# The batch loop of a two-layer graph kernel: a fetch hint for its back edge

**Profiler page.** The page is one execution under the profiler, slowest core; times in us unless marked ns, Lnnn a source line. Parts: engine busy times, 40 slices in busy tenths (PEclk is TensorE's granted clock), DMA queues, the critical chain, the costliest instruction groups (busy, mean ns, idle before and its releaser), DMA issues. The chain is left out here.

```text
span 2686.1 us, 57522 instructions
## 1 busy us (share of the span) xinstructions
PE 2363.6 (88%) x21760; PEld 1929.8 (72%) x21760; DVE 1773.7 (66%) x3946; ACT 1421.1 (53%) x2776; POOL 792.2 (29%) x720
## 2 busy tenths in 40 slices
PE   3899879998799987998979989799887998879988
PEld 3668866788667875768857688577876678757786
DVE  5787448864488645885558755587556874568744
ACT  3775237842387424883248723587236762367523
POOL 1320243212432134311342114331153211533015
PEclk9999999999899998999989999899998999989999
DMA  7312232122411224112241211412114131232213
GB/s 247 93 51 95 61 95 67 51 95 60 119 56 37 95 64 117 55 50 84 62 129 53 100 37 48 131 55 102 58 41 124 46 113 57 60 92 64 95 56 85
DMA packets 185513, 214.96 MB, mean 80 GB/s; under 512 B 14025, under 2 KB 151762, under 8 KB 182866
## 3 DMA queue, kind: packets, MB, share of 16 engines
q1 hardware_dynamic: 185170, 210.45, 25.4%
HBM read 150.62 MB, written 31.46 MB: 68 GB/s over the span
## 5 line engine op out<-in xcount | busy, mean ns | idle before, releaser
L1154 DVE CUSTOM_DVE_ANT_0 psum<-psum,bias 128x1024 f32<-128x1024 f32 x512 | 629.4, 1231 | 259.2 <-PE psum L1241 249.5
L1250 PE MATMUL psum<-ident,prob 128*128 128x128 f32 x4096 | 573.2, 284 | 16.4 <-DVE pt L1176 16.4
L1070 ACT ACTIVATE prob<-psum,negmax 128x1024 f32<-128x1024 f32 x512 | 572.2, 1118 | 18.4 <-DVE negmax L1154 18.4
L1250 PEld LDWEIGHTS psum<-ident,prob 128*128 128x128 f32 x4096 | 454.1, 144 | 123.4 <-issue 121.9
L1241 PE MATMUL psum<-late_or_stacks 96*128 96x512 f32 x1024 | 380.1, 455 | 110.1 <-PEq L992 59.8
L1081 ACT ACTIVATE pt<-psum 128x512 f32<-128x512 f32 x640 | 369.4, 597 | 184.8 <-PE psum L1250 184.8
L376 POOL TENSOR_SCALAR bias<-adj_i 128x1024 f32<-128x1024 int32 x65 | 243.9, 3752 | 730.2 <-DVE negmax L1154 545.6
L1263 PE MATMUL psum<-pt,vtok 128*32 128x128 f32 x8192 | 328.4, 279 | 2.7 <-DVE pt L1176 2.5
L433 ACT ACTIVATE tmp<-psum,cols 128x256 f32<-128x256 f32 (+1 forms) x388 | 199.5, 528 | 235.7 <-PE psum L453 118.4
L1263 PEld LDWEIGHTS psum<-pt,vtok 128*32 128x32 f32 x8192 | 193.6, 109 | 179.0 <-issue 173.8
L1176 DVE COPY pt<-psum 128x512 f32<-128x512 f32 x384 | 264.8, 689 | 13.8 <-PE psum L1250 13.8
(11 more groups left out here) (138 smaller groups left out, 4723.6 us busy)
## 6 DMA issues: line engine op xcount, KB each, us to landing
late_or_stacks<-late_weights SPq DMA_DIRECT2D x16, 2560.0 KB, 12.2
adj_i<-in_adj SPq DMA_DIRECT2D x65, 512.0 KB, 4.0
adj_i<-in_adj_t SPq DMA_DIRECT2D x64, 512.0 KB, 4.2
late_or_stacks<-qk_parts SPq DMA_DIRECT2D x216, 128.0 KB, 2.4
late_or_stacks<-q_parts SPq DMA_DIRECT2D x195, 128.0 KB, 2.6
q_parts<-qk_parts SPq DMA_DIRECT2D x34, 512.0 KB, 3.9
xin<-in_x SPq DMA_DIRECT2D x9, 1024.0 KB, 5.2
out_y<-x SPq DMA_DIRECT2D x64, 128.0 KB, 1.7
```

The source lines that it names most:

```text
L1070: act.activation(prob[:, s % 2, :], plan.room(("s", s)), ACT.Exp, bias=negmax[:, s:s + 1], scale=-1.0, accum_out=rowsum[:, s:s + 1]).then_ ...
L1154: dve.tensor_tensor_reduce(plan.room(("s", s)), plan.room(("s", s)), bias[:, t % 2, :], -1.0, BIG, ALU.add, ALU.min, negmax[:, s:s + 1]).t ...
L1250: ins = pe.transpose(plan.room(("t", s, i))[:, k * P:(k + 1) * P], prob[:, s % 2, (4 * i + k) * P:(4 * i + k + 1) * P], ident[:, :])
```

**Timings so far.**

- time, median of 3 runs: 2680.13 us (2679.23 to 2685.22)
- profiled execution's own time: 2687.89 us
- its span in the trace: 2686.1 us
- granted TensorE clock, mean: 0.957
- PE busy: 2363.6 us (88%), 21760 instructions
- DVE busy: 1773.7 us (66%)
- ACT busy: 1421.1 us (53%)
- POOL busy: 792.2 us (29%)
- instruction queue q8: 207 packets, 3.39 MB
- instruction queue q14: 136 packets, 1.11 MB

**Task.**

```python
def layer0(x, adj):                       # x (8,1024,256), adj (8,1024,1024) of 0 and 1
    nx = ln(x, ln1_g, ln1_b)
    q, k, v = heads(nx @ wq + bq), heads(nx @ wk + bk), heads(nx @ wv + bv)   # 8 heads of 32
    bias = where(adj > 0, 0.1 * adj * adj, -inf)
    attn = softmax(q @ k.T / sqrt(32) + bias)
    x1 = x + (merge(attn @ v) @ wo + bo)
    return x1 + gelu(ln(x1, ln2_g, ln2_b) @ w1 + b1) @ w2 + b2

def layer1(adj, hid):
    mask = (adj[None] == [1, 2, 3, 4])
    agg = (mask / (mask.sum(-1) + 1e-8)) @ hid        # transposed neighbours, per label
    out = relu(concat(agg) @ Wd.T + bd)
    r = sigmoid(out @ Wri.T + bri + hid @ Wrh.T + brh)
    z = sigmoid(out @ Wzi.T + bzi + hid @ Wzh.T + bzh)
    n = tanh(out @ Wni.T + bni + r * (hid @ Wnh.T + bnh))
    return ln((1 - z) * n + z * hid) * gamma + beta
```

**Modification.** The loop over batches is built with a hint of its back edge. The helper that builds the loop then puts one instruction at the head of the body for each of the five engines, and ties it to that engine's closing branch. Nothing else is changed.

```diff
         nc.sync.sem_inc(y_out, 16 * TT)
-        with nc.Fori(0, NBATCH) as b:
+        with nc.Fori(0, NBATCH, hint_back_edge=True) as b:
 
             nc.sync.sem_clear(span(batch_sems))
             nc.all_engine_barrier()
```

**Outcome.** The edit saved 0.88% of the run time.

| | before | after |
|---|---|---|
| time, median (four runs each) | 2680.56 us (2679.23 to 2685.22) | 2657.69 us (2655.77 to 2659.94) |
| ratio | | 0.9912, 95% interval 0.9895 to 0.9929 |
| profiled execution's own time | 2687.89 us | 2655.77 us |
| its span | 2686.1 us | 2653.8 us |
| granted TensorE clock, mean | 0.957 | 0.964 |

The account below looks back on a forecast made before the run. The prediction took TensorE as busy most of the time but idle at batch turns; 3.5 us of lateness over seven turns gave 24.5 us to win and a forecast of 2656 us. The text given does not state its range.

Parts of the forecast that it names:

- The main cause: At the batch loop's turn, engines with long bodies reach the opening barrier late, fetching the loop's head after the taken branch.
- The sum: At the loop's opening barrier, the 3.5 us from SyncE's to TensorE's drain, taken for seven turns: 24.5 us.
- What it left standing: At the turn, the rest of TensorE's idle gap belongs to the second layer's end and SyncE's last loads.
- The rival of no effect: At the back edge, thousands of instructions and a branch in the body's middle make the hint void; chance not given.
- The rival of one engine: At the opening barrier, a hint helping TensorE alone wins only 7 us, VectorE and ScalarE then holding it; chance not given.
- The slower side: In the loop body, early loads displace code still to run, causing a second stall; size and chance not given.

**Why the prediction was right.**

**The main cause.** At each of the seven turns of the batch loop the barrier at the loop's head waited for the last engine, and the engines were late because, as I read the traces, the code of the loop's head was loaded only after the branch. The last engine was TensorE in six turns, and VectorE by 0.06 us in one. Summed over the seven turns, the last engine came 24.4 us after SyncE, the last one with work of its own; with the hint on all engines it came 0.8 us after it. The measured medians differ by 22.9 us (2680.56 to 2657.69, ratio 0.9912, 0.9895 to 0.9929). TensorE's closing branch took 3770 ns (median) and takes 359 ns with the hint; seven times the difference is 23.9 us. Three measurements carry the reading that they waited for code. In the first turn before the change, one packet on q8 and two on q14 began about 1 to 1.7 us after the branches, before the late engines came; in the six other turns one on q8 and two on q14 began 0.7 to 1.6 us after the start of TensorE's branch. After the change no instruction packet begins from the branches until the barrier is open, in any turn. And in its first turn every engine ran the loop's head by 396.2 us, though the last packet had ended at 387.3 us, so that code had come ahead of the branch, as the prediction had it. What no run shows is what TensorE's branch waits for within its 3770 ns: the packet on q8 fills 1.0 to 1.4 us of them.

**The sum.** The prediction read the 3.5 us between SyncE's and TensorE's drains (with which the engines enter the barrier) at the last turn as the cost of one turn, and took it seven times: 24.5 us. Over all seven turns of the kernel before that lateness is 24.4 us in total (3.0 to 3.9 us each), so the one turn that was read was a fair sample. After the change 0.8 us of it is left, and TensorE's wait for the barrier fell by 22.6 us, from 59.8 to 37.2 us. The forecast of 2656 us stands beside 2657.69 us measured. That the two agree to 2 us is partly luck: the interval allows a gain of 19 to 28 us, and the kernel before had a median of 2677.0 us in 25 other runs.

**What it left standing.** The prediction said that the rest of TensorE's idle gap at the turn belongs to the end of the second layer and to SyncE's last loads. That held: in the first turn 5.00 of 9.56 us are left, and SyncE issues loads and stores until 394.97 us, while the barrier opens at 396.4 us. The next batch's first query load was said to be just there when TensorE starts; TensorE started 0.3 us after the barrier opened, as it did in the kernel before, and the trace puts no load behind its wait.

**The rival of no effect.** It was feared that thousands of instructions and a branch in the middle of the body would make the hint void. They did not here: TensorE's first hint runs at 71.2 us and its branch at 395.6 us, 324 us later, with 2705 matmuls and the branch of L1354 (3410 ns or more) between them, and its seven closing branches took 342 to 374 ns instead of 3326 to 4207. Nor does the gain come from having one more instruction at the loop's head: a drain in the hint's place on all engines left the kernel at 2678.86 us (ratio 1.0005, 0.9993 to 1.0017).

**The rival of one engine.** The prediction said that a hint which helped TensorE alone would win only 7 us, because VectorE and ScalarE would hold the barrier 1.0 us a turn earlier. With the hint on TensorE alone the kernel was 8.6 us faster (5.6 to 11.5) and VectorE or ScalarE was last in every turn, 2.5 to 3.3 us after SyncE. The lateness of the last engine fell by 4.8 us, from 24.4 to 19.6 us. With the hint on all the others the time did not change (ratio 0.9994, 0.9983 to 1.0005). So the parts do not add up: nothing and 8.6 us apart, 22.9 us together. The cost of a turn here was the lateness of the last engine, and the hint paid in full only when all three late engines had it. With hints on TensorE, VectorE and ScalarE alone the kernel took 2657.23 us, beside 2657.69 us with all five: the whole gain within the noise.

**The slower side.** That an early load takes room from code still to run was my conjecture, and no run shows it. I expected such a second stall to show as more packets and as longer waits in the body. There are fewer packets: 200 for 207 on q8 and 114 for 136 on q14. The one other long branch of TensorE, into the second layer, is no longer than before (3630 ns after, 3832 ns before, medians). The counts show one block fewer at a turn, not one more. In both kernels one block on q8 starts 9.1 to 10.5 us ahead of TensorE's branch; before the change two more follow it, 1.0 to 1.6 and 4.1 to 4.9 us after the branch's start, and after the change only one, 1.0 to 1.1 us after it. Which code a block held is not shown.

**What to carry to other kernels.**

Where a hardware loop opens with a barrier, read in the trace when each engine enters it, by the starts of its drains. The first entry, which no jump back precedes, shows how close together they came without one (0.4 us here, 70.8 to 71.2 us). The lateness of the last engine against the last one that still had work, summed over the turns, is what a hint of the back edge gave here (24.4 us read, 22.9 us won). Give the hint to every engine that is late: the full gain came only with all three late engines hinted, and without hints on the two that came early the time was the same (2657.23 and 2657.69 us).

**What was not expected of the hardware.**

The same cost shows differently by engine. On TensorE it lies in the branch's own record (3770 ns). On VectorE and ScalarE the branch takes 63 and 45 ns, and some 3 us (2.5 to 3.5) are missing between it and the drain of the barrier.

A branch of the same length stands once more in each iteration, where the body jumps to the second layer for one label (L1354). With the back edge hinted it is still there:

```profile
L1354 ACTq COMPARE_BRANCH  x8: 107/107/127, 291.1 to 2549.0; - x8
L1354 DVEq COMPARE_BRANCH  x8: 140/140/157, 291.2 to 2549.0; - x8
L1354 PEldq COMPARE_BRANCH  x8: 3410/3630/3935, 291.2 to 2549.1; - x8
```

On TensorE this branch took 3832 ns (median) before and takes 3630 ns now; in the four kernels of the experiments it took 3578 to 3820 ns. So the hint of the back edge takes little or nothing off it. In eight iterations this branch takes some 29 us of TensorE's time; whether a hint of its own would win any of that no run shows. On the hinted ScalarE and VectorE it became longer, from 45 to 107 ns and from 63 to 140 ns. On SyncE it is 45 ns in the kernel whose hints leave SyncE out and 141 ns where it is hinted. The hint instruction itself takes 31 to 56 ns (medians). The hint's own time and these longer branches are small beside the 3.3 us that a turn won (22.9 / 7).
